# An adaptive-layernorm block with attention and a routed FFN: inverse gates in small form, ranks worked out at the slot, weight diagonals built ahead, and short second halves

### What is the reference?

```python
h = layernorm(x) * (1 + ca) + sa                 # x: (4, 256, 256); mod = silu(c) @ wmod gives sa, ca, ga, sb, cb, gb
x = x + ga * attn(h)                             # windowed squared-relu attention, |ga|, |gb| at least 0.25
h = layernorm(x) * (1 + cb) + sb
x = x + gb * ffn(h)

def ffn(hidden):                                 # 1024 tokens, H=256, I=128, E=32, K=4, C=256
    xn = rmsnorm(hidden) * norm_w
    scores = softmax(xn @ gate_w.T)
    topk_w, topk_ids = top_k(scores, 4);  topk_w = topk_w / sum(topk_w)
    buf[e, pos] = xn[tok]                        # rows of each expert in order, at most C, the rest dropped
    g, u = split(buf @ w13);  eo = (silu(g) * u) @ w2
    routed[tok] += eo[e, pos] * topk_w
    shared = (silu(xn @ sh_gate) * (xn @ sh_up)) @ sh_down
    return hidden + routed + shared
```

### What was edited?

- The reciprocal of the gate is taken once on four rows ([4, 256]) and spread over 128 partitions by TensorE with `batch_row`; the residual is multiplied by it (`ungate`) before routing of batch 3 ends, and TensorE adds it to the shared expert in `shared_down`.
- `tails` goes away. A row carries only its address in a scaled form; the rank is worked out from the choices by `match_rows` at the expert (`is_lt` and `add` in place of `is_equal` and `mult`). The ranks that the weights need are computed once for all tiles (`ranks`), after `place(3)`.
- `shared_silu(0)` and `(1)`, `shared_act(0)` and `(1)` and `shared_down(0)` stand ahead of the end of the routing of batch 3.
- The diagonals are built by ScalarE before the experts. VectorE and TensorE sum four tiles each; GpSimd multiplies VectorE's tiles by the gate. Eight instead of four idle products stand ahead of the sum.
- `contrib_dram` is laid out so that each partition reads 8 KB in one piece for planes 0 to 2.
- Experts with 129 to 160 rows transpose and give back 32 rows in the second half, not 128.

```diff
--- before.py
+++ after.py
@@ -46,12 +46,12 @@
 WARM, WARM_AGAIN = 4, 2
-SCALED = (0, 3, 6)
-SUMMED = (1, 2, 4, 5, 7)
+SCALED = (0, 2, 4, 6)
+SUMMED = (1, 3, 5, 7)
 DIAGS = len(SUMMED) * TOPK
-SPIN = 4
-COMBINED = (0, 1, 3, 2, 4, 6, 5, 7)
+SPIN = 8
+TAIL_UNIT = float(B * T)
 WROW = KB * 2 * I + D
...
@@ -158,7 +157,8 @@
         slot_i = sb("slot_i", [P, TILES, TOPK], I32)
-        inverse_gate = sb("inverse_gate", [P, B, D])
+        inverse_gate = sb("inverse_gate", [B, D])
+        batch_row = sb("batch_row", [B, B, P])
         margin = sb("margin", [P, TILES, TOPK])
...
@@ -362,14 +362,14 @@
-            contrib_rows = contrib_dram.rearrange("(k b p n) d -> k b p n d", k=TOPK, b=B, n=NT)
-            planes = contrib_dram.rearrange("(k b p n) d -> k p b n d", k=TOPK, b=B, n=NT)
+            contrib_rows = contrib_dram.rearrange("(k p b n) d -> k b p n d", k=TOPK, b=B, n=NT)
+            planes = contrib_dram.rearrange("(k p n) d -> k p n d", k=TOPK, p=P)
...
                 if k < TOPK - 1:
-                    sp.dma_start(contrib[:, k, :, :].rearrange("p (b n) d -> p b n d", n=NT), planes[k]).then_inc(plane_loaded[k], 16)
+                    sp.dma_start(contrib[:, k, :, :], planes[k]).then_inc(plane_loaded[k], 16)
                 else:
@@ -383,9 +383,11 @@
             out_tiles = out.rearrange("b (n p) d -> (b n) p d", p=P)
-            for i, n in enumerate(COMBINED):
-                sp.wait_ge(out_ready, i + 1)
-                sp.dma_start(out_tiles[n], res[:, n, :]).then_inc(stored, 16)
+            for b in range(B):
+                sp.wait_ge(sum_gated, b + 1)
+                sp.dma_start(out_tiles[SUMMED[b]], res[:, SUMMED[b], :]).then_inc(stored, 16)
+                sp.wait_ge(acc_gated, b + 1)
+                sp.dma_start(out_tiles[SCALED[b]], res[:, SCALED[b], :]).then_inc(stored, 16)
             sp.wait_ge(stored, 16 * TILES)
@@ -503,6 +505,18 @@
+            def spread_inverse(first):
+                pe.wait_ge(gate_inverted, 1)
+                pe.wait_ge(relu_done, B)
+                if first:
+                    pe.wait_ge(base_gated, first)
+                else:
+                    pe.wait_ge(consts, 8)
+                for i in range(2):
+                    pe.matmul(two(b_sim)[:, i, :], batch_row[:, first + i, :], inverse_gate[:, :],
+                              start=True, stop=True).then_inc(inverse_spread, 1)
             def shared_up(b):
@@ -519,8 +533,10 @@
                     pe.wait_ge(base_ready, b - 1)
-                for n in range(NT):
-                    mm = pe.matmul(o[:, n, :], sh_act[:, b % 2, n * P:(n + 1) * P], shd[:, :], start=True, stop=True)
+                pe.wait_ge(base_gated, b + 1)
+                for n in range(NT):
+                    pe.matmul(o[:, n, :], sh_act[:, b % 2, n * P:(n + 1) * P], shd[:, :], start=True, stop=False)
+                    mm = pe.matmul(o[:, n, :], ident[:, :], res[:, NT * b + n, :], start=False, stop=True)
                 mm.then_inc(sh_down_mm, 1)
@@ -610,16 +626,18 @@
             shared_up(0)
+            spread_inverse(0)
             prefix(2)
...
             logits_of(3)
+            spread_inverse(2)
+            shared_down(0)
             prefix(3)
...
             pe.matmul(counts_out, ones[:, :], earlier[:, B % 2, :], start=True, stop=True).then_inc(counts_mm, 1)
-            shared_down(0)
             shared_down(1)
@@ -657,7 +675,7 @@
-                by_width(n, transposes, (P, CAP))
+                by_width(n, transposes, (P, P + P // 4, CAP))
@@ -720,13 +738,13 @@
+            pe.wait_ge(eo_ready, E)
+            for i, n in enumerate(SUMMED):
+                pe.matmul((b_q, b_k, b_v, b_o)[i][:, 0:D], ident[:, :], res[:, n, :], start=True, stop=False)
             for i in range(SPIN):
...
             pe.wait_ge(diag_ready, DIAGS)
-            pe.wait_ge(eo_ready, E)
-            for i, n in enumerate(SUMMED):
-                pe.matmul((b_q, b_k, b_v, b_o, b_in)[i][:, 0:D], ident[:, :], res[:, n, :], start=True, stop=False)
             pe.wait_ge(contrib_ready, 1)
@@ -734,7 +752,7 @@
                         pe.wait_ge(last_loaded[n // NT], 16)
-                    mm = pe.matmul((b_q, b_k, b_v, b_o, b_in)[i][:, 0:D], diag[i][:, k, :], contrib[:, k, n, :],
+                    mm = pe.matmul((b_q, b_k, b_v, b_o)[i][:, 0:D], diag[i][:, k, :], contrib[:, k, n, :],
                                    start=False, stop=(k == TOPK - 1))
@@ -833,18 +851,14 @@
-            def tails(b):
-                js = slice(NT * b, NT * b + NT)
-                dve.tensor_tensor(below[:, :, :, :], choice[:, js, None, :].to_broadcast([P, NT, TOPK, TOPK]),
-                                  choice[:, js, :, None].to_broadcast([P, NT, TOPK, TOPK]), ALU.is_lt).then_inc(below_done, 1)
-                dve.wait_ge(below_done, b + 1)
-                dve.tensor_reduce(rank[:, js, :], below[:, :, :, :], AX.X, ALU.add).then_inc(rank_done, 1)
-                dve.wait_ge(rank_done, b + 1)
-                if b == 0:
-                    dve.wait_ge(consts, 6)
-                dve.scalar_tensor_tensor(out=rows[:, js, D + TOPK:ROW], in0=rank[:, js, :], scalar=float(B * T),
-                                         in1=address_far[:, js, None].to_broadcast([P, NT, TOPK]),
-                                         op0=ALU.mult, op1=ALU.add).then_inc(tail_ready, 1)
+            def ranks():
+                dve.tensor_tensor(below[:, :, :, :], choice[:, :, None, :].to_broadcast([P, TILES, TOPK, TOPK]),
+                                  choice[:, :, :, None].to_broadcast([P, TILES, TOPK, TOPK]), ALU.is_lt).then_inc(below_done, 1)
+                dve.wait_ge(below_done, 1)
+                dve.tensor_reduce(rank[:, :, :], below[:, :, :, :], AX.X, ALU.add).then_inc(rank_done, 1)
+                dve.wait_ge(rank_done, 1)
+                dve.tensor_tensor(ranked[:, :, :, :], rank[:, :, None, :].to_broadcast([P, TILES, TOPK, TOPK]),
+                                  expert[:, None, 0:TOPK, None].to_broadcast([P, TILES, TOPK, TOPK]), ALU.is_equal).then_inc(rank_eq, 1)
@@ -875,17 +889,14 @@
                 dve.wait_ge(ssq_done, NT * b + NT)
-                dve.tensor_tensor(h_tok[:, js, :], h_tok[:, js, :], two((b_v, b_o)[b % 2]), ALU.add).then_inc(base_ready, 1)
-            def gate_base(b):
+                dve.tensor_tensor(res[:, js, :], h_tok[:, js, :], two((b_v, b_o)[b % 2]), ALU.add).then_inc(base_ready, 1)
+            def ungate(b):
                 js = slice(NT * b, NT * b + NT)
-                dve.reciprocal(inverse_gate[:, b, :], modB[:, b, 3, :]).then_inc(gate_inverted, 1)
-                dve.wait_ge(gate_inverted, b + 1)
-                dve.wait_ge(base_ready, b + 1)
-                dve.tensor_tensor(res[:, js, :], res[:, js, :], inverse_gate[:, b, None, :].to_broadcast([P, NT, D]),
+                dve.wait_ge(inverse_spread, b + 1)
+                dve.wait_ge(centred_done, NT * b + NT)
+                dve.tensor_tensor(res[:, js, :], res[:, js, :], two(b_sim)[:, b % 2, None, :].to_broadcast([P, NT, D]),
                                   ALU.mult).then_inc(base_gated, 1)
-                dve.wait_ge(base_gated, b + 1)
-                dve.tensor_tensor(res[:, js, :], res[:, js, :], h_tok[:, js, :], ALU.add).then_inc(base_done, 1)
@@ -940,7 +951,6 @@
             add_attention(1)
-            tails(0)
             place(0)
@@ -952,21 +962,24 @@
             ffn_input(2)
-            tails(1)
             place(1)
...
             rms_norm(2)
+            dve.wait_ge(mod_step, 5)
+            dve.reciprocal(inverse_gate[:, :], mod[:, 5, :]).then_inc(gate_inverted, 1)
...
             centre(3)
-            tails(2)
             place(2)
...
             rms_norm(3)
+            ungate(0)
+            ungate(1)
+            shared_act(0)
+            shared_act(1)
             route(3)
-            tails(3)
             place(3)
@@ -975,24 +988,11 @@
                               ALU.subtract).then_inc(margin_done, 1)
-            shared_act(0)
-            shared_act(1)
+            ranks()
             shared_add(0)
-            shared_add(1)
-            gate_base(0)
-            shared_act(2)
-            gate_base(1)
-            shared_act(3)
-            shared_add(2)
-            gate_base(2)
-            shared_add(3)
-            gate_base(3)
             dve.wait_ge(exp_done, 1)
             dve.tensor_reduce(wsum[:, :], wts_scored[:, :, :], AX.X, ALU.add).then_inc(wsum_done, 1)
-            dve.tensor_tensor(ranked[:, :, :, :], rank[:, :, None, :].to_broadcast([P, TILES, TOPK, TOPK]),
-                              expert[:, None, 0:TOPK, None].to_broadcast([P, TILES, TOPK, TOPK]), ALU.is_equal).then_inc(rank_eq, 1)
+            ungate(2)
             dve.wait_ge(wsum_done, 1)
@@ -1004,6 +1004,12 @@
             dve.tensor_reduce(wts[:, :, :], ranked[:, :, :, :], AX.X, ALU.add).then_inc(wts_ready, 1)
+            shared_add(1)
+            ungate(3)
+            shared_act(2)
```

(98 more changed lines are left out.)

### What does the profiler show before the change?

The page is one execution under the profiler, slowest core; times in us unless marked ns, Lnnn a source line. Parts: engine busy times, 40 slices in busy tenths (PEclk is TensorE's granted clock), DMA queues, the critical chain, the costliest instruction groups (busy, mean ns, idle before and its releaser), DMA issues.

```text
span 183.9 us, 3450 instructions
## 1 busy us (share of the span) xinstructions
PE 150.1 (82%) x876; PEld 124.6 (68%) x876; DVE 119.4 (65%) x387; ACT 67.2 (37%) x155; POOL 82.6 (45%) x99
## 2 busy tenths in 40 slices
PE   7999887977758642994399998999999989974990
PEld 5456765865657541862389977999999879763880
DVE  6246688297986828399966545676686776712364
ACT  4234327135351151040064533444455487800000
POOL 7000000006877877774003765777777784660000
PEclk9999999999999985597569999999999999996699
DMA  5999589999999989982728995645644541169925
GB/s 181 375 361 424 224 366 416 416 400 373 388 386 388 362 270 334 391 302 88 233 82 226 337 367 171 191 138 148 189 142 143 175 147 50 59 151 393 392 106 198
DMA packets 32428, 48.21 MB, mean 262 GB/s; under 512 B 3935, under 2 KB 26245, under 8 KB 31376
## 3 DMA queue, kind: packets, MB, share of 16 engines
q1 hardware_dynamic: 28048, 37.72, 59.9%
q0 software_dynamic: 3792, 8.53, 12.4%
q10 hardware_dynamic: 560, 1.59, 2.3%
HBM read 29.59 MB, written 20.20 MB: 271 GB/s over the span
## 4 chain that ended last, share of the span: by engine, by line
PE 45%; DMA 17%; DVE 13%; issue 11%; POOL 7%; ACT 3%; POOLq 2%; SPq 1%; ACTq 0%; DVEq 0%
PE bank L671 18%; PE bank L682 10%; POOL slots L1288 7%; PE bank L656 6%; PE bank L737 5%; DMA sb_modB<-mod_rows 5%; DMA sb_weights<-in_L_wmod_dram 3%; DMA sb_weights<-contrib 3%; PE bank L531 2%; DMA mod_rows<-sb_mod 2%; DMA slots<-sb_rows,sb_slot_i 2%; DMA sb_xin<-slots 1%; DMA contrib<-sb_eo,sb_back_i 1%; SPq L311 1%; DVE sb_bn L747 1%
## 5 line engine op out<-in xcount | busy, mean ns | idle before, releaser
L1373 POOL DMA_INDIRECT contrib<-sb_eo,sb_back_i x47 | 46.0, 979 | 33.1 <-DVE sb_back_i L1023 19.2
L1288 POOL DMA_INDIRECT slots<-sb_rows,sb_slot_i x32 | 33.3, 1039 | 47.8 <-DVE sb_slot_i L865 38.1
L671 PE MATMUL bank<-sb_xT,sb_weights 128*128 128x128 f32 (+3 forms) x256 | 39.8, 299 | 1.8 <-DVE sb_act L1028 0.9
L671 PEld LDWEIGHTS bank<-sb_xT,sb_weights 128*128 128x128 f32 x256 | 35.1, 195 | 3.3 <-issue 2.9
L1220 ACT ACTIVATE sb_xT<-bank 128x512 f32<-128x512 f32 x32 | 19.1, 597 | 25.0 <-PE bank L656 24.9
L682 PE MATMUL bank<-sb_weights,sb_act 128*128 128x256 f32 x94 | 26.0, 384 | 0.5 <-DVE sb_act L1028 0.3
L1028 DVE TENSOR_TENSOR sb_act<-sb_g_act,bank 128x256 f32<-128x256 f32 x32 | 13.5, 421 | 15.9 <-ACT sb_g_act L1225 14.1
L1033 DVE COPY sb_eo<-bank 128x512 f32<-128x512 f32 x32 | 21.8, 681 | 0.0
L656 PE MATMUL bank<-sb_ident,sb_xin 128*128 128x128 f32 x94 | 16.4, 287 | 3.3 <-DMA sb_xin<-slots 3.3
L656 PEld LDWEIGHTS bank<-sb_ident,sb_xin 128*128 128x128 f32 x94 | 13.1, 150 | 7.0 <-issue 4.0
L1225 ACT ACTIVATE sb_g_act<-bank 128x256 f32<-128x256 f32 x32 | 12.2, 381 | 14.2 <-PE bank L671 14.2
(11 more groups left out here) (152 smaller groups left out, 232.7 us busy)
## 6 DMA issues: line engine op xcount, KB each, us to landing
slots<-sb_xin SPq DMA_DIRECT2D x8, 1056.0 KB, 11.7
sb_weights<-in_L_ffn_w_dram SPq DMA_DIRECT2D x32, 256.0 KB, 4.8
sb_xin<-slots SPq DMA_DIRECT2D x16, 264.0 KB, 3.0
sb_weights<-in_L_ffn_w_dram SPq DMA_DIRECT2D x32, 128.0 KB, 6.7
sb_weights<-contrib SPq DMA_DIRECT2D x3, 1024.0 KB, 6.2
sb_xin<-slots SPq DMA_DIRECT2D x16, 132.0 KB, 2.8
sb_modB<-mod_rows SPq DMA_DIRECT2D x4, 512.0 KB, 13.2
sb_res<-in_L_attn_x_dram SPq DMA_DIRECT2D x4, 256.0 KB, 8.7
```

What stands on the lines that cost most here:

```text
L671: mm = pe.matmul(two((b_q, b_k)[u % 2])[:, i, 0:width], w13_sb[:, e, k, i * I:(i + 1) * I], xT[:, u % 2, k, 0:width], start=(k == 0), stop ...
L1288: pool.indirect_dma_start(slots_dram, bass.IndirectOffsetOnAxis(ap=slot_i[:, j, k:k + 1], axis=0), rows[:, j, :], None, bounds_check=E * C ...
L1373: pool.indirect_dma_start(contrib_dram, bass.IndirectOffsetOnAxis(ap=back_i[:, r, h:h + 1], axis=0), eo[:, r, h, :], None, bounds_check=la ...
```

### What were the times without the change?

| | |
|---|---|
| median of 3 runs | 184.98 us (184.74 to 187.01) |
| the profiled execution | 185.68 us, span 183.9 us |
| TensorE busy | 150.1 us (82%) |
| VectorE busy | 119.4 us (65%) |
| ScalarE busy | 67.2 us (37%) |
| GpSimd busy | 82.6 us (45%) |
| granted TensorE clock, mean | 0.926 |

### What happened to the run time?

The edit cost 3.6% of the run time.

| | before | after |
|---|---|---|
| median | 184.86 us (4 runs) | 192.16 us (4 runs, 191.51 to 195.82) |
| ratio | | 1.036 (95%: 1.0276 to 1.0444), slower |
| span of the profiled execution | 183.9 us | 190.1 us |
| granted TensorE clock, mean | 0.926 | 0.932 |

What follows compares the result with a forecast made beforehand. GpSimd's dispatches were to bound the start, TensorE the experts, loading and summing planes the end. 185.0 + 1.3 - 1.5 - 1.6 - 1.5 - 0.4 = 181.3 us, range 178.5 to 184.5.

Steps and rivals of the forecast that it cites:

- VectorE and GpSimd at the end: Kernel end, in the rival case: they give back what TensorE saved; with a GpSimd stall, 185.3 us, no gain.
- The transposes of 32 rows: Experts of 129 to 160 rows: transposing takes 0.3 us instead of 0.44, saving 1.5 us over 11 experts.
- The work ahead of the last prefix sums: Dispatch, last batch: twelve matmul instructions cost 5.7 us at half clock, some 1.5 hidden; loss taken as about 1.3 us.
- The clock: Stretch before the last prefix sums: half clock costs 5.7 us, full clock about half, nearly hidden; loss taken between.
- the last batch no slack: Dispatch: last batch's addresses are written at 72.6 us and GpSimd starts on them at 73.75, leaving no slack.
- The diagonals: Experts: diagonals interrupting the chain, 0.42 us and a second copy group in two places, go away; 1.6 us saved.
- The end up to the landing: Loading and summing planes: 1.5 us off for fewer TensorE products and warmer clock, 0.4 us for reads and scatter.
- the reads and the scatter: Kernel end: 8 KB reads and the shorter last scatter save 0.4 us.

### Why was the prediction wrong?

**The main cause is the close of GpSimd's program, which the prediction put at nothing.** The change gives GpSimd four multiplications at the very end. GpSimd closes its program with a drain of about 6.6 us, whatever it did last; it used to start at 167.6 us and was hidden under the sum of the planes. Now it is recorded from 182.6 us on, with the last multiplication of 0.72 us, and ends at 189.9, 4.5 us after the last output has landed at 185.4. That is some 4.3 of the 6.2 us by which the span grew. With VectorE doing these multiplications instead, the changed kernel took 187.2 us in place of 191.9. With only a wait added at the end of GpSimd's program in the kernel before, no work at all, 4.8 us passed between landing and end in the one run taken, against 0.4. The prediction named VectorE and GpSimd at the end as a possible loss, by their work; it was the drain.

**The transposes of 32 rows were priced with the wrong sign.** The prediction took the four transposes of an expert of 129 to 160 rows from 0.44 us down to 0.3 with fewer rows, for eleven experts, and so 1.5 us saved. In the trace the four rose from 0.44 to 0.55 us and the products behind them from 1.25 to 1.35: 0.2 us lost at each such expert at full clock. With full width put back the last expert was reached 2.6 us earlier and the changed kernel took 189.0 us; in the kernel before, narrow transposes alone made the same steps of 0.21 us. "TensorEngine Tiling (Array Packing)" of the Trainium skill, section Key Properties, says that changing the tiling mode drains TensorE. By that rule, the trace agrees: the time is lost at the passage from 128-row operands to 32-row ones and back. From start to start it is 0.11 us between two wide transposes, 0.20 at the passage to the narrow ones, 0.08 between these, and 0.15 from the last of them to the products, where 0.11 is usual; the first product then holds up the second by 0.1 us more. The trace does not record the mode itself.

**The work ahead of the last prefix sums was seen, but its term was put too low.** The twelve matrix instructions placed there were priced at 0.47 us each at half clock, 5.7 us, less 1.5 us hidden, and then a loss of only 1.3 us was taken, between half and full clock. The clock did stand at 0.50 from 66 to 73.6 us, and the twelve took 5.6 us; the prefix sums came 3.8 us later, GpSimd idled for 4.4 us, and the experts started 1.95 us late although the dispatch had begun 1.1 us early. With the prefix sums put first they started 3.4 us earlier and the kernel took 188.7 us. The clock was no toss-up: before the change it stood at 0.50 from 69.2 to 78 us. A second slip worked the other way. The prediction gave the last batch no slack, as it took the dispatch at 73.75 us for the first of that batch; it is the 24th of 32, and the 25th started at 75.04, about 1.5 us after its addresses could have been used. Without this slack the same delay would have cost that much more.

**The diagonals brought next to nothing.** 1.6 us had been counted for taking ScalarE's copies out of the last eight experts. With the three costly parts undone, expert 23 ran 2.38 us ahead of the kernel before and expert 31 2.45 us ahead: 0.07 us for the eight. Two waits seen in the chain had been added up as if the chain had no other way to be as long. Part of what took their place stands in the trace with the three parts undone: the lead fell to 1.82 us at expert 24, where TensorE idled 0.81 us until ScalarE had copied the transposed rows (before the change it idled 0.25 us there, for VectorE), and rose to 2.77 at expert 28. What took the rest back was not tested.

**The end up to the landing was forecast about right.** 1.9 us were expected from fewer products, a warmer clock, larger reads and a shorter last scatter; from the last expert's output to the landing of all output it was 2.44 us less in the changed kernel. How these parts share it was not taken apart, so no run shows the 0.4 us that the reads and the scatter were given.

By stages, up to the start of the experts, in them, to the landing and to the end, the forecast was +1.3, -3.1, -1.9 and 0 us; measured were +1.95, +2.35, -2.44 and +4.3.

With the gate on VectorE, full-width transposes and the prefix sums first, the rest of the change took 181.7 us, 1.7% under the kernel before (0.9832, 0.9727 to 0.9937). That the figure is near the forecast of 181.3 us is chance. Its gain came by stages as -1.35, -0.7, -2.0 and 0 us: the dispatch, forecast as a loss, was a gain, its last one starting at 83.47 us in place of 84.18, and the experts gave a fraction of what was forecast.

### What carries over to other kernels?

Before an idle engine is given the last step of a kernel, look at what closes its program: find the record of its drain in the trace, and add its length to the new end of its work. Before work is placed ahead of a chain, count out the chain's slack, and price the work at the clock that the same stretch already shows, not between two clocks. A narrower operand among wide ones can cost more than it saves: look for the interval at the passage, not for the rows.

### What did the runs show of the hardware that was not expected?

- GpSimd's closing drain took 6.61 us in the kernel before, 6.60 with the gate on VectorE, 6.61 with all three parts undone, 6.53 behind a bare wait, and 7.32 where it was recorded from the start of a multiplication of 0.72 us on. In these traces it is a fixed cost, and on the path only when GpSimd ends late. What it waits for is not shown.
- Transposes of 32 rows between products of 128 rows: 0.55 us for four, of which two have 32 rows, instead of 0.44, and 0.1 us more on the products behind them.
- GpSimd's indirect DMA hardly depends on the rows: 0.88 us for 32 rows and 0.97 for 128.
